# Four graph-attention layers on eight cores: SBUF tiles from fixed sets per stage, or from a table of pages

## The chip, the cores and the metric

The kernel runs on all 8 cores of one Trainium2 chip, the same program on each, each core with its own share of the data. A time is the device time in microseconds (us) of the slowest core. TensorE (PE), VectorE (DVE), ScalarE (ACT), GpSimd (POOL) and SyncE (SP, which only starts transfers here) run their own instruction streams and meet at semaphores.

## The reference

128 graphs of N = 128 nodes with F = 256 features, and one adjacency matrix for all. Four layers follow each other, each on the layer-normalised x and each added to x:

```python
# stage a, layer 0 (units are called a; HID = 512)
h = relu(relu(LN(x)) @ mlp1_w + mlp1_b)
h = elu(gat(h, W_fc, a_fc)) + h         # no mask; elu inside gat too
h = relu(h @ mlp2_w + mlp2_b)
x = x + relu(elu(gat(h, W_hand, a_hand, adj)) + h)     # masked
# stage b1, layer 1: 4-head GAT with adj
x = x + elu(gat4(relu(LN(x)), W, a, adj))
# stage b2, layer 2: q, k, v attention of 4 heads with adj, output projection
x = x + attention(relu(LN(x)), wq, wk, wv, wo, adj)
# stage c, layer 3: h = relu(LN(x)), scores = leaky_relu((h W1)(h W2)^T)
x = x + relu(softmax(scores with adj) @ (h @ W3))
```

gat(h, W, a): hw = h W; scores e[i, j] = leaky_relu(hw[i].a_src + hw[j].a_dst), a softmax over j, and its product with hw.

## The kernel before

Each core has 16 graphs, in 8 units of G = 2. A unit goes through stage a, b1, b2 and c; on every engine the work of one unit for one step is a small function such as `xt(u)` (transposes of the normalised x), `h1(u, j)`, `p(u, 0)` (transposes of the attention of the first gat), `v1`, `m2`, `h2`, `v2`, `y0` (the end of stage a), `bx(u, l)`, `v_l1`, `y_l2` and `x_c`, `g_c`, `h_c`, `s_c`, `p_c`, `y_c` of stage c. A matmul of float32 is three matmuls of a high and a low part (L393 to L395).

The order of these calls on each engine is written out by hand: TensorE's at L655 to L680, ScalarE's at L862 to L900, VectorE's at L1182 to L1232, GpSimd's at L1305 to L1317. Each engine runs down its list, and every function waits for semaphores of the steps ahead of it: `full(name, u)` says that a bank of PSUM is written, `taken(name, u)` that it was read out. The banks are given out by the table `BANK_JOBS` (L16 to L40). On VectorE `a_stats(u)` (L973, L977) and `a_normalise(u)` (L982) make the first layer norm; `dots` (L1022) and `less_max` (L1034) make the attention's scores and their row maxima, `elu_f` is L1053; `y_l2` is L1149, `y_c` L1179, `c_normalise` L982 and `c_stats` L973 on tiles c and c_last. TensorE's `p` is at L404, and `v_l1` at L568.

SBUF: stage a has three sets of tiles, unit u uses set u % 3 (`A_UNITS = 3`, L124 to L141). Stages b1 and b2 have an even and an odd set, and unit 7 a third one ("last") that lies over stage a's memory (L143 to L159). Stage c has one set and a last one for unit 7 (L162 to L167). The functions that write such a tile first wait until the unit that had the set before is done with it: `xt_hi(u)` waits for `a2_f(u - 3)` (L696), `a_normalise(u)` for `out1_split(u - 3)` (L994), `c_normalise(u)` for `y_c(u - 1)` (L1158 to L1161), and so on.

Weights are loaded as float32 and split into high and low parts. Until they are split (`weight_hi` on ScalarE, `weight_lo`, L918, on VectorE) they lie in tiles of stage b, of stage c and in x5, x6 and x7; the adjacency lies in x4. So SP does this at the end of its loads (L360 to L368):

```python
sp.wait_ge(consts_ready, 2)
load_x(UNITS - 4)
for u, name in zip(range(UNITS - 3, UNITS), ("w_q", "w_k", "w_o")):
    sp.wait_ge(w_split, SPLIT[name])
    load_x(u)
```

## Time and profile before

| | us |
|---|---|
| median of three runs | 377.94 (377.45 to 378.15) |
| the profiled execution | 377.17 |
| its span, first to last instruction of the slowest core | 375.4 |

| engine | busy us | share of the span | instructions |
|---|---|---|---|
| TensorE, matmul | 337.2 | 90% | 2536 |
| TensorE, weight load | 304.4 | 81% | 2536 |
| VectorE | 290.2 | 77% | 775 |
| ScalarE | 267.7 | 71% | 772 |
| GpSimd | 115.2 | 31% | 154 |

A share is busy time over the span of the slowest core, here core 5; TensorE's matmul time contains overlaps of neighbours and is no peak rate. All eight cores span 374.1 to 375.4 us, at a mean granted TensorE clock of 0.976 to 0.982 of full speed.

### The profile page before, as it was taken

The page shows a single profiled execution, that of the slowest core. Times are in us where ns is not written, and L with a number is a line of the kernel's source. Part 1 is how long each engine was busy: PE and PEld are TensorE (multiplying, and loading weights), DVE is VectorE, ACT ScalarE, POOL GpSimd, SP SyncE. Part 2 cuts the span into 40 slices and gives each one's busy share as a digit, 9 for nine tenths or more (in the row PEclk, how much of TensorE's full clock was granted, in tenths as well). Part 3 has the DMA queues.
Part 4 walks back from the last instruction along what each step waited for, and adds up shares of the span by engine and source line. Part 5 has one row for each costly group of instructions (what it writes and reads, how often), then busy time and mean ns, then how long its engine had stood idle before and what let it go on. Part 6 is the DMA issues. An engine that isn't in the chain of part 4 may idle for free.

```text
span 375.4 us, 7284 instructions; the slowest of 8 cores (374.1 to 375.4 us)
## 1 busy us (share of the span) xinstructions
PE 337.2 (90%) x2536; PEld 304.4 (81%) x2536; DVE 290.2 (77%) x775; ACT 267.7 (71%) x772; POOL 115.2 (31%) x154
## 2 busy tenths in 40 slices
PE   7698997799979989999999899999899889967874
PEld 7686986788868978898899889888898878856663
DVE  4688998998899599899797996788997858462342
ACT  2647766779759969966978789559959859615333
POOL 2002202061151353525113324144351653340231
PEclk9899899999999999999999999999999999989699
DMA  7885100000000000000000000000000000000001
...
DMA packets 10787, 10.50 MB, mean 28 GB/s; under 512 B 2176, under 2 KB 9728, under 8 KB 10752
## 3 DMA queue, kind: packets, MB, share of 16 engines
...
## 4 chain that ended last, share of the span: by engine, by line
PE 42%; DVE 26%; ACT 23%; issue 4%; POOL 4%; POOLq 0%; DVEq 0%; ACTq 0%
PE bank L393 9%; PE bank L394 8%; PE bank L395 8%; ACT bz_even L802 4%; PE bank L404 4%; ACT bz_odd L802 3%; DVE a_in_hi_float L1022 3%; PE bank L568 2%; PE bank L448 2%; DVE a_in_lo_float L1022 2%; POOL b_rs L1251 2%; PE bank L488 2%; DVE b_st L973 1%; ACT o L706 1%; DVE a_mid_lo L1006 1%
## 5 line engine op out<-in xcount | busy, mean ns | idle before, releaser
L1264 POOL TENSOR_TENSOR az<-az,a_inv 128x256 f32<-128x256 f32 x16 | 10.3, 641 | 70.7 <-DVE a_inv L1038 70.6
L1274 POOL TENSOR_TENSOR bz_even<-bz_even,b_inv 128x512 f32<-128x512 f32 x16 | 17.5, 1091 | 31.6 <-DVE b_inv L1124 21.6
L393 PE MATMUL bank<-fc_w_hi,a_mid_hi 128*128 128x512 f32 x64 | 25.6, 401 | 0.0
L394 PE MATMUL bank<-fc_w_lo,a_mid_hi 128*128 128x512 f32 x64 | 25.0, 390 | 0.0
L395 PE MATMUL bank<-fc_w_hi,a_mid_lo 128*128 128x512 f32 x64 | 25.0, 390 | 0.0
L393 PE MATMUL bank<-a_in_hi,mlp_w_hi 128*128 128x256 f32 x64 | 19.7, 308 | 3.9 <-DVE a_in_lo L1000 3.9
L1274 POOL TENSOR_TENSOR bz_odd<-bz_odd,b_inv 128x512 f32<-128x512 f32 x12 | 13.4, 1124 | 24.4 <-DVE b_inv L1120 21.2
L393 PE MATMUL bank<-a_mid_hi,mlp_w_hi 128*128 128x256 f32 x64 | 18.9, 295 | 1.4 <-DVE a_mid_lo L1058 1.4
L715 ACT ACTIVATE ah<-bank 128x512 f32<-128x512 f32 x16 | 9.7, 605 | 13.3 <-PE bank L395 13.2
L394 PE MATMUL bank<-a_in_lo,mlp_w_hi 128*128 128x256 f32 x64 | 18.7, 292 | 0.0
L395 PE MATMUL bank<-a_in_hi,mlp_w_lo 128*128 128x256 f32 x64 | 18.6, 291 | 0.0
L394 PE MATMUL bank<-a_mid_lo,mlp_w_hi 128*128 128x256 f32 x64 | 18.1, 282 | 0.0
L395 PE MATMUL bank<-a_mid_hi,mlp_w_lo 128*128 128x256 f32 x64 | 18.1, 282 | 0.0
L488 PE MATMUL bank<-apt,ah 128*128 128x128 f32 x128 | 17.5, 289 | 0.2 <-issue 0.2
L706 ACT ACTIVATE o<-bank,mlp_b 128x256 f32<-128x256 f32 x32 | 13.5, 484 | 5.1 <-PE bank L395 4.9
L488 PEld LDWEIGHTS bank<-apt,ah 128*128 128x128 f32 x128 | 16.4, 202 | 0.8 <-issue 0.6
L393 PEld LDWEIGHTS bank<-a_in_hi,mlp_w_hi 128*128 128x128 f32 x64 | 12.9, 201 | 4.6 <-DVE a_in_lo L1000 4.4
L1045 DVE SCALAR_TENSOR_TENSOR o<-bank,o 128x512 f32<-128x512 f32 x24 | 16.3, 681 | 0.0
L1006 DVE TENSOR_TENSOR a_mid_lo<-o,a_mid_hi 128x512 fp32r<-128x512 f32 x16 | 13.2, 836 | 4.0 <-ACT a_mid_hi L711 3.9
L1022 DVE SCALAR_TENSOR_TENSOR a_in_lo_float<-ah,fc_a 128x512 f32<-128x512 f32 x16 | 11.8, 736 | 5.5 <-ACT ah L715 5.3
L1249 POOL TENSOR_TENSOR b_ve<-b_mv,eps_t 128x2 f32<-128x2 f32 x16 | 4.2, 266 | 37.9 <-DVE b_mv L977 37.9
L730 ACT ACTIVATE az<-az,a_max 128x128 f32<-128x128 f32 x32 | 12.7, 402 | 3.8 <-DVE a_max L1034 3.8
...
## 6 DMA issues: line engine op xcount, KB each, us to landing
...
```

Source lines behind the costliest of these rows:

```text
L393: nc.tensor.matmul(psum, lhs[0], rhs[0], start=start, stop=False)
L394: nc.tensor.matmul(psum, lhs[0], rhs[1], start=False, stop=False)
L395: return nc.tensor.matmul(psum, lhs[1], rhs[0], start=False, stop=stop)
L404: last = nc.tensor.transpose(psum[:, i * P:(i + 1) * P], s, ident[:, :])
L488: last = nc.tensor.matmul(psum[:, i * T + g * N:i * T + (g + 1) * N], ah[u % A_UNITS][:, g, c * P:(c + 1) * P], apt[u % A_UNITS][:, g * N: ...
L706: last = nc.scalar.activation(o1[u % A_UNITS][:, m, :], bank("m1", u, j)[:, i * T:(i + 1) * T], ACT.Relu, bias=mlp1_b[:, m:m + 1])
L730: last = nc.scalar.activation(z, z, ACT.Exp, bias=a_max[u % A_UNITS][:, g:g + 1], accum_out=a_sum[u % A_UNITS][:, g:g + 1])
L802: last = nc.scalar.activation(bz[bs(u)][:, g, h * N:(h + 1) * N], src[:, h * N:(h + 1) * N], ACT.Exp, bias=b_max[bs(u)][:, g, h:h + 1], sc ...
L1006: nc.vector.tensor_tensor(a_mid[1][u % A_UNITS][:, r, :], o1[u % A_UNITS][:, r, :], a_mid[0][u % A_UNITS][:, r, :], ALU.subtract).then_inc ...
L1022: last = nc.vector.scalar_tensor_tensor(out=aE(u, k)[:, 0:a.shape[2]], in0=h, scalar=1.0, in1=a[:, k, :], op0=ALU.mult, op1=ALU.mult, accu ...
L1045: nc.vector.scalar_tensor_tensor(out=aR(u, k % 2), in0=bank(name, u, j)[:, :], scalar=0.0, in1=aR(u, k % 2), op0=ALU.max, op1=ALU.add).the ...
L1274: nc.gpsimd.tensor_tensor(z, z, spread(b_inv[bs(u)][:, g, :]), ALU.mult).then_inc(S[f"b{l}_norm"], 1)
```

## The change

All tiles of the units are now tenants of pages. There are 53 pages of 2 KB per partition (128 x 512 float32) and two pairs for the rows of stage b1; `PAGE_TILES` lists for each the tiles that live there one after the other, `w:3:0` being weight 3 in staging, `amid:0:2` part 2 of the tile amid of unit 0. 491 tiles, 436 of which have a tenant ahead of them. `ends` says by which signals a tile's last use is known, and `room` waits for those of the tenant ahead; it stands at the top of each function that writes a tile. It takes the place of the waits on the unit of the same set. There are 303 such waits on ScalarE, 183 on VectorE and 10 on GpSimd, none on TensorE and SP. Small statistics have 48 columns per unit of their own.

Weights and the adjacency have pages of their own for staging, so SP loads x3 to x7 with no wait. These five loads share one semaphore.

`BANK_JOBS` and the orders of TensorE, ScalarE, VectorE and GpSimd are new. The calls in them are the same ones, 316, 402, 431 and 112.

```diff
+PAGE_TILES = (
+    "adj:0:0 bmid:1:0 e:2:0 o1:5:1 cw:1:0 cw:5:0",
+    "w:0:0 ain:2:1 amid:3:3 bpt1:0:0 bz2:0:1 bin1:2:0 wh:3:0 bf:4:0 bin1:5:0 bz2:4:0 bin2:6:1 hd:7:1",
...
+        stat = [sb(f"stat{u}", [P, 48]) for u in range(UNITS)]
+        pages, pages_r = [], []
+        for i in range(len(PAGE_TILES)):
+            pages.append(sb(f"page{i}", [P, W]))
+            pages_r.append(nc.alloc_sbuf_tensor_at(f"page{i}_f32r", [P, W], f32r, offset=nc.sbuf_base - 4 * W))
...
+        def ends(name, u, k):
+            return {
+                "w": lambda: [(w_split, u + 1)], "f": lambda: [(J["fold"].taken, u + 1)], "adj": lambda: [(consts_ready, 2)],
+                "axn": lambda: [full("xt", u)], "ain": lambda: [full("m1", u, 1)], "o1": lambda: [(S["out1_split"], at(u, 2, k))],
...
+                "cxn": lambda: [full("3x", u)], "cin": lambda: [full("3g", u), full("3h", u), (S["c_whole"], at(u, 1, 0))],
...
+        def room(engine, name, u, k=0):
+            tenant = tenants[name, u, k]
+            if tenant:
+                for signal in ends(*tenant):
+                    engine.wait_ge(*signal)
...
-        x_loaded = [sem(f"x{u}_loaded") for u in range(UNITS - 3)]
-        x_loaded += [x_loaded[u] for u in range(3)]
-        X_LOADED = [16] * (UNITS - 3) + [32] * 3
+        x_loaded = [sem(f"x{u}_loaded") for u in range(3)]
+        x_loaded += [sem("x_rest_loaded")] * (UNITS - 3)
+        X_LOADED = [16] * 3 + [16 * (UNITS - 3)] * (UNITS - 3)
...
-                sp.wait_ge(consts_ready, 2)
-                load_x(UNITS - 4)
-
-                for u, name in zip(range(UNITS - 3, UNITS), ("w_q", "w_k", "w_o")):
-                    sp.wait_ge(w_split, SPLIT[name])
+                for u in range(3, UNITS):
                     load_x(u)
...
                 def xt_hi(u):
+                    room(act, "ain", u, 0)
                     act.wait_ge(*full("xt", u))
-                    if u >= A_UNITS:
-                        act.wait_ge(S["a2_f"], at(u - A_UNITS, 1, 0))
```

VectorE's order at the start, before and after:

```diff
-                input_consts(0); dots(0, 0, 1); diag(0, 0); dots(1, 0, 0); less_max(0, 0); a_stats(2); weight_lo(0, 4); inverse(0, 0)
-                weight_lo(0, 5); a_normalise(2); dots(1, 0, 1); weight_lo(0, 6); diag(1, 0); xt_lo(2); elu_u(0, 0); elu_u(0, 1)
+                input_consts(0); dots(0, 0, 1); diag(0, 0); dots(1, 0, 0); a_stats(2); a_stats(3); less_max(0, 0); folded(0, 0)
```

behind which come inverse(0,0), a_stats(4), a_normalise(2), (3) and (4), dots(1,0,1), weight_lo(0,4) and elu_u(0,0). TensorE's at the start (h1(1,1) and fold(0,0) now stand ahead of p(0,0)) and at the end:

```diff
-                warm(0, 0); warm(0, 1); xt(0); m1(0, 0); m1(0, 1); xt(1); m1(1, 0); m1(1, 1); h1(0, 0); h1(0, 1); h1(1, 0); fold(0, 0)
-                s1(0); h1(1, 1); p(0, 0); xt(2); v1(0, 0); v1(0, 1); s1(1); fold(0, 1); m1(2, 0); m1(2, 1); p(1, 0); m2(0, 0); m2(0, 1)
+                warm(0, 0); warm(0, 1); xt(0); m1(0, 0); m1(0, 1); xt(1); m1(1, 0); m1(1, 1); h1(0, 0); h1(0, 1); h1(1, 0); h1(1, 1); s1(0)
+                fold(0, 0); p(0, 0); fold(0, 1); v1(0, 0); v1(0, 1); xt(2); xt(3); xt(4); s1(1); m1(2, 0); m1(2, 1); m2(0, 0); p(1, 0)
...
-                s_c(4); bp(7, 1, 0); bp(7, 1, 1); v_l2(6); v_l1(7); p_c(4); y_l2(6); y_c(4); x_c(5); h_c(5); bx(7, 2); g_c(5); qk(7, "2q")
-                qk(7, "2k"); nodes(7, 2); s_l2(7); s_c(5); bp(7, 2, 0); bp(7, 2, 1); p_c(5); v_l2(7); y_c(5); y_l2(7); x_c(6); h_c(6)
-                x_c(7); g_c(6); g_c(7); s_c(6); s_c(7); h_c(7); p_c(6); p_c(7); y_c(6); y_c(7)
+                bp(7, 1, 1); y_l2(6); v_l1(7); s_c(4); x_c(5); p_c(3); y_c(2); h_c(4); y_c(3); g_c(5); bx(7, 2); p_c(4); x_c(6); s_c(5)
+                qk(7, "2k"); qk(7, "2q"); h_c(5); s_l2(7); nodes(7, 2); y_c(4); p_c(5); g_c(6); y_c(5); bp(7, 2, 0); bp(7, 2, 1); s_c(6)
+                v_l2(7); h_c(6); y_l2(7); p_c(6); y_c(6); x_c(7); g_c(7); h_c(7); s_c(7); p_c(7); y_c(7)
```

and VectorE's at the end:

```diff
-                b_inverse(7, 1, 1); less_max_c(4); inverse_c(4); heads_lo(6); elu(7); y_l2(6); y_c(4); c_normalise(5); c_stats(6)
-                b_stats(7, 2); x_c_lo(5); b_normalise(7, 2); bx_lo(7, 2); v_bias(7); b_max2(7, 0); b_max2(7, 1); b_inverse(7, 2, 0)
+                y_l2(6); c_normalise(5); c_stats(6); elu(7); less_max_c(4); b_stats(7, 2); inverse_c(4); x_c_lo(5); c_normalise(6)
+                b_normalise(7, 2); y_c(2); y_c(3); bx_lo(7, 2); x_c_lo(6); less_max_c(5); inverse_c(5); b_max2(7, 0); b_max2(7, 1)
```

The projections' helpers on TensorE (`project` and others) are given tiles of one page each instead of long ones; their matmuls are the same. Two further stretches of TensorE's order moved: stage a of units 5 to 7 stands earlier, and stage c later (y_c(0) now stands behind y0(7), before it stood behind s2(5)).

## Rows read from the trace of the kernel before

**Rows 1.** The page's first line.
```profile
span 375.4 us, 7284 instructions; the slowest of 8 cores (374.1 to 375.4 us)
```

**Rows 2.** Windows of the slowest core: length, busy us (instructions) by engine, TensorE's granted clock, DMA share, GB/s.
```profile
25.00:50.00 25.00, 23.12 (x142) 20.80 (x141) 22.27 (x68) 17.14 (x41) 4.39 (x6) 0.93 0.38 110
50.00:75.00 25.00, 21.14 (x141) 18.18 (x140) 23.52 (x69) 15.92 (x41) 2.47 (x5) 1.00 0.04 11
...
300.00:325.00 25.00, 23.63 (x211) 21.24 (x209) 15.56 (x45) 19.95 (x66) 11.49 (x15) 1.00 0.04 12
325.00:350.00 25.00, 17.93 (x128) 15.71 (x126) 11.83 (x30) 9.52 (x32) 7.03 (x10) 0.88 0.03 11
```

**Rows 3.** The loads of x3 to x7 on SP: issue ns, first and last start, landing.
```profile
L319 SPq DMA_DIRECT2D x<-in_x x5: 367/368/467, 26.9 to 49.3; - x5
...
DMA to landing us min/median/max: 2.7/2.9/6.8
```

**Rows 4.** VectorE's timeline around 32 us: start, length, line, operation.
```profile
31.11 0.42 DVE L1034 TENSOR_REDUCE a_max<-az 128x2 f32<-128x256 f32 x1
...
32.33 0.15 DVE L977 BATCH_NORM_AGGREGATE a_mv<-a_st 128x2 f32<-128x6 f32 x1
```

**Rows 5.** GpSimd's and TensorE's timelines around 35 us; in brackets idle time and its releaser.
```profile
34.23 0.60 POOL L1264 TENSOR_TENSOR az<-az,a_inv 128x256 f32<-128x256 f32 x1
...
34.98 0.41 PE L404 MATMUL bank<-ident,az 128*128 128x128 f32 x2 [1.81 <-POOL az L1264]
```

**Rows 6.** Short windows of the start, columns as in rows 2.
```profile
25.00:30.00 5.00, 5.00 (x28) 4.30 (x27) 3.85 (x17) 1.20 (x2) 0.00 (x0) 1.00 0.95 294
...
36.00:38.00 2.00, 2.00 (x14) 2.00 (x14) 2.00 (x6) 1.72 (x3) 0.00 (x0) 0.65 0.02 6
38.00:40.00 2.00, 2.00 (x8) 1.82 (x8) 1.35 (x4) 0.92 (x2) 0.00 (x0) 0.50 0.51 131
```

**Rows 7.** TensorE's waits, 75 to 325 us: us in total, times, longest.
```profile
PE bank L514 <- DVE apt L1029: 1.7, 1, 1.7
...
PE bank L404 <- DVE bt_last L982: 1.2, 1, 1.2
...
PE bank L404 <- DVE c L982: 0.6, 2, 0.4
...
PE bank L393 <- DVE c_in_lo L1166: 0.2, 1, 0.2
```

**Rows 8.** The chain that ended last, from 323 us: start, length, what.
```profile
323.77 1.94 PE bank L568 x16
...
327.70 0.69 DVE x L1149
...
329.09 0.75 DVE c L982 x2
...
330.97 0.64 DVE b_st L973 x2
...
339.64 0.12 PE bank L393
...
354.60 0.70 DVE x L1179
...
356.17 0.70 DVE x L1149
...
359.02 1.70 DVE c_last L982 x2
```

**Rows 9.** VectorE's timeline at 52 us and at 99 us, the distance of starts.
```profile
51.76 0.68 DVE L1053 SCALAR_TENSOR_TENSOR o<-a_in_hi_float,o 128x512 f32<-128x512 f32 x1
52.36 0.69 DVE L1053 SCALAR_TENSOR_TENSOR o<-a_in_lo_float,o 128x512 f32<-128x512 f32 x1
...
98.73 0.68 DVE L1045 SCALAR_TENSOR_TENSOR o<-bank,o 128x512 f32<-128x512 f32 x1
99.42 0.69 DVE L1131 SCALAR_TENSOR_TENSOR x<-bank,x 128x512 f32<-128x512 f32 x1
```

More of the change, by code:

```diff
@@ L644, in p_c @@
                     pe.wait_ge(S["c_norm"], at(u, 1, 0))
-                    transposes(psum, [cz(u)[:, g * N:(g + 1) * N] for g in range(G)]).then_inc(J["3p"].full, 1)
+                    transposes(psum, [tile("zc", u)[:, g * N:(g + 1) * N] for g in range(G)]).then_inc(J["3p"].full, 1)
                 def y_c(u):
@@ L1210, in _ @@
-                xt_lo(7); y0(4); b_inverse(2, 2, 0); out1_lo(5, 1); b_inverse(2, 2, 1); m1_lo(7, 0); m2_lo(5); elu(3); less_max(6, 0)
-                b_stats(3, 2); inverse(6, 0); b_stats(4, 1); dots(5, 1, 0); less_max_c(0); dots(5, 1, 1); b_normalise(4, 1); inverse_c(0)
-                b_normalise(3, 2); diag(5, 1); m1_lo(7, 1); heads_lo(2); elu_u(6, 0); bx_lo(3, 2); elu_f(6, 0); elu_u(6, 1); y_l2(2)
-                elu_f(6, 1); out1_lo(6, 0); bx_lo(4, 1); less_max(5, 1); out1_lo(6, 1); y_c(0); inverse(5, 1); c_normalise(1); c_stats(2)
@@ L1222, in _ @@
-                b_normalise(5, 2); b_normalise(6, 1); m2_lo(7); y_l2(4); less_max_c(2); bx_lo(6, 1); bx_lo(5, 2); inverse_c(2)
-                dots(7, 1, 0); dots(7, 1, 1); f_split(6); diag(7, 1); rows_2(6); rows_3(6); less_max(7, 1); inverse(7, 1); b_less_max(6, 0)
-                b_less_max(6, 1); v_bias(5); y_c(2); c_normalise(3); b_inverse(6, 1, 0); b_max2(5, 0); b_max2(5, 1); b_inverse(6, 1, 1)
-                c_stats(4); b_inverse(5, 2, 0); elu_u(7, 2); x_c_lo(3); elu_f(7, 2); b_inverse(5, 2, 1); elu(6); y0(7); b_stats(6, 2)
@@ new lines, in _ @@
+                elu_f(5, 0); elu_f(5, 1); less_max(4, 1); out1_lo(5, 0); elu(2); b_inverse(3, 1, 0); b_stats(2, 2); b_inverse(3, 1, 1)
+                inverse(4, 1); b_normalise(2, 2); dots(6, 0, 1); out1_lo(5, 1); dots(7, 0, 0); bx_lo(2, 2); elu_u(4, 2); heads_lo(1)
+                elu_f(4, 2); diag(6, 0); elu(3); y_l2(1); y0(4); c_stats(1); v_bias(2); b_stats(3, 2); b_stats(4, 1); c_normalise(1)
+                b_normalise(3, 2); b_normalise(4, 1); m2_lo(5); b_max2(2, 0); b_max2(2, 1); x_c_lo(1); bx_lo(4, 1); bx_lo(3, 2)
@@ L1234, in _ @@
+                c_stats(7); y_c(6); c_normalise(7); x_c_lo(7); less_max_c(7); inverse_c(7); y_c(7)
             @block.gpsimd
```

693 lines of the change are left out of this document (348 added, 345 removed), and 97 rows, old and new, of tables (BANK_JOBS, PAGE_TILES).

## The prediction

> **What bounds the kernel now.** I read the page's first lines first. The slowest core spans 375.4 us [rows 1]; the profiled execution took 377.17, so 1.8 us lie beside the span, and it stands 0.8 below the median of 377.94. I make the sum against 377.17 and carry the difference over to the median. 0.2% of this is 0.76 us, about what a measurement of this kernel can tell from no change.
>
> Then the windows, to see which engine has no room where [rows 2]. From 25 to 75 us TensorE works 23.1 and 21.1 of each 25 us, but VectorE is at 22.3 and 23.5: that is where VectorE sets the pace. Later TensorE leads (23.6 of 25 from 300 to 325, where VectorE has 15.6), so it is the bound there. After 325 it falls to 17.9 of 25 and its granted clock to 0.88: what bounds there is the dependent chain of the last units. So three stretches have three limits, and a page table that takes away memory waits can only earn where a memory wait ends last. Third, the queues: SP issues the five loads x3 to x7 between 26.9 and 49.3 us, as the last four wait for staging space; the slowest landed 6.8 us after its issue, the median one 2.9 [rows 3]; the slow ones are the first two, which stand behind the weights. Fourth, TensorE's waits from 75 to 325 us [rows 7], and last the chain that ended last, from 324 us on [rows 8].
>
> **The change part by part.**
>
> *Instructions.* Each engine issues the same set of jobs as before (TensorE 316, ScalarE 402, VectorE 431, GpSimd 112), on the same shapes: nothing is removed and nothing added but waits. 436 tiles take over a page from another, and each writer of such a tile first waits for the end signals of the previous tenant: 303 added waits on ScalarE, 183 on VectorE, 10 on GpSimd. None is on TensorE or SP.
>
> *What a satisfied wait costs.* The trace has no room wait. The nearest rows are the exponential unit's operations at L1053, which wait for two signals and start 0.60 us apart [rows 9]: that is the pace of the engine, so a wait that is already met costs nothing there. L1045 and L1131 at 98.73 and 99.42 start 0.69 apart, 0.09 slower. So 183 waits cost between 0 and 16 us of VectorE (183 x 0.09); and of that only what falls in its own stretch, 25 to 75 us, some 40 waits (3.6 us), is in nobody's shadow. I take 0, by L1053, as both its operations carry the kind of wait that is added, and keep the 3.6 for the range.
>
> *Start: the x loads.* Before, x4 to x7 wait for staging space; now nothing holds them and SP issues all five after the last weight, at 26.9 + 0.5 each. But they share one semaphore, and a_stats(3) waits for all five (80). The queues are full at this time (0.95 busy, 294 GB/s from 25 to 30 us [rows 6]). The second of the loads lands at 27.4 + 6.8 = 34.2; three more of 0.262 MB at 294 GB/s take 0.89 each, so x7 lands at 34.2 + 2.7 = 36.9. VectorE's new order is dots(1,0,0), a_stats(2), a_stats(3), and only then less_max(0,0). In the trace dots(1,0,0) ends at 31.1, where less_max(0,0) starts, and a_stats(2) behind that takes from 31.5 to 32.5 [rows 4], 0.95; so VectorE stands at a_stats(3) at 32.05 and waits until 36.9: 4.9 us. Behind it on VectorE stand less_max(0,0), folded(0,0), inverse(0,0), and so the exp on ScalarE, the norm on GpSimd and the transposes p(0,0) on TensorE: less_max then runs at 36.9 + 0.95 = 37.9, is done at 38.3, exp takes 0.95, the inverse with folded ahead of it 0.5, the norm 0.6 [rows 5], and p(0,0) starts at 40.3 against 34.98 before [rows 5]. What TensorE has besides (fold(0,0)) is short; it idles some 7 us, against 1.81 before [rows 5]. VectorE is the bound here with 1.5 to 2.7 us of slack in 25, so I price this at the whole stall, **+4.9**. Bounds: 0, if the slack of 25 to 75 us (2.7 + 1.5) and the loads that are early later on take it up; and 6.9 (less_max from 31.1 to 38.0) + 1.7 of lost clock, 8.6. The 1.7 comes from this: after the wait of 1.81 us TensorE was granted 0.65 from 36 to 38 and 0.50 from 38 to 40 [rows 5, 6], which is 2 x 0.35 + 2 x 0.50 of full speed lost; it was lost before too, so it counts only if the longer wait loses as much again. The Trainium skill (TensorE: Matmul & The Clock Gate, What's actually happening) says that the gate sets the clock by how busy the array has been of late, and the rows agree; by it 1.7 would come on top of the 4.9, and the sum would be 373.8.
>
> *Middle, 75 to 325 us.* The single set of stage c and the set of the last unit cause waits: TensorE waited on c_normalise (c) 0.6, on c_in_lo 0.2 and on bt_last 1.2 [rows 7]. These tiles now have pages of their own turn, so **-2.0**. All sixteen groups of TensorE's waits there add to 11.5 us, from 1.7 down to 0.2 [rows 7], which is the most that the new order could give; 0 is the least. The new order also takes stage a of units 5 to 7 earlier and stage c later. Summed over TensorE's orders (0.12 us for each matmul of 256 columns [rows 8], 0.23 for 512), the work left behind v_l1(7) grows from 28.2 to 31.2 us. That much less stands before it: v_l1(7), which is bound by TensorE's sum, ends 3.0 x 1.1 (25 us over 22.6 busy, the mean of the first three windows of [rows 2]) = 3.3 us earlier: **-3.3**. Bounds: 0 (if VectorE, whose work left behind elu(7) is 15.7 against 16.5, doesn't follow) and 3.3.
>
> *Tail.* v_l1(7) ended at 325.7 [rows 8] and the span at 375.4: 49.7 us for a remainder of 28.2 us of TensorE's work. What in it is not unit 7's own chain? From 327.1 to 331.0 VectorE does y_l2(6), y_c(4), c_normalise(5) and c_stats(6) ahead of b_stats(7,2): 3.3. From 354.6 to 356.2 y_c(5) and c_normalise(6) stand ahead of y_l2(7): 1.6 [rows 8]. c_normalise(7) takes 1.70 and c_normalise(5), of the same shape, 0.75: 0.9 [rows 8]. Unit 6 runs as a pair with unit 7, its h_c, s_c and y_c each ahead of 7's on TensorE: 1.4 + 0.9 + 0.9, and an estimated 1.8 for g_c and p_c of unit 6 and their evacuations. Sum 10.8, so unit 7 by itself needs 38.9. In the new order y_c(4), y_c(5) and s_c(6) sit between the steps of unit 7, y_c(6) is before x_c(7), and behind y_l2(7) only unit 7 is left (6.5 us of TensorE's work against 10.8). But more of stage c has to fit in: y_c(0) now has 57.8 us of TensorE's work behind it, before 130. I take half, **-5.4**; bounds 0 and -10.8.
>
> Sum: 4.9 - 2.0 - 3.3 - 5.4 = **-5.8**. 377.17 - 5.8 = 371.4 for a profiled execution (span 369.6), and 377.94 - 5.8 = **372.1** for the median.
>
> **The rivals.**
>
> B, *the middle also runs closer* (0.18). With the pages no tile waits for a fixed set: if half of the 11.5 us of waits on TensorE from 75 to 325 vanish and the 50 to 75 us window (3.9 us idle on TensorE) gets 1 to 2 fuller, the time is 372.1 - 5.8 + 2.0 (taken already) - 1.5 = 366.8; with all of them gone it is about 361, and I take 365 for the case. For: many waits, of 0.2 to 1.7 us each. Against: the reasons named in them are VectorE, ScalarE and GpSimd results, not memory. The Trainium skill (Perfetto Trace Analysis, Optimization Strategy) says that a gap that repeats on the engine that should be full can mean too little SBUF or PSUM for the next tile; by it this rival would be the likeliest. Of the gaps here only 2.0 us end in such a tile.
>
> C, *gains and stall cancel* (0.10): tail at its least, -1, and the middle -3.3 with nothing else: 377.9 + 4.9 - 4.3 = 378.5.
>
> D, *the other side: the shared semaphore* (0.22). The mechanism is the stall at a_stats(3): if its price is 8.6 instead of 4.9, because VectorE is late by 6.9 for everything in 32 to 75 us and TensorE runs at half clock, and the later order doesn't earn the tail, the time is 377.9 + 8.6 - 2.0 = 384.5. It decides from where the stall costs more than tail and shift give back (10.7 if all I take is earned, 3.3 if only the shift is). For: VectorE has 1.5 to 2.7 us of room in this stretch. Against: later loads come early, a_stats(4) and a_normalise(3) and (4) are done in the same place, which VectorE then needn't do.
>
> E, *satisfied waits cost* (0.08): 3.6 us to 16 us on VectorE, 376 to 388, about 381.
>
> The forecast itself (0.42): 368 to 376 on its own.
>
> **How the numbers follow.** Faster: the forecast and B, 0.60 in all; of C 0.09 is within 0.2% of before; slower: D, E and a rest of C, 0.31. The range goes down to B's far end (362, all but 0.05) and up to D's middle (384): about 2 in 10 are outside.
>
> **What the profile after would show.** The start: an idle time of VectorE of 4 to 5 us ahead of the L973 of a_stats(3), ended by a DMA of x at about 37, p(0,0) at about 40, and a granted clock of 0.5 to 0.7 from 40 to 44. If the first statistics after 32 us start before 35, the first term is wrong. The shift: v_l1(7)'s last matmul (its L568 rows) at 325.7 + 4.9 - 2.0 - 3.3 = 325.3, then 44.3 us to the end; if there are still 49, the tail earned nothing. In the chain, y_c(4) and c_normalise(5) no longer lie ahead of b_stats(7,2). In the waits of TensorE the groups ended by c and bt_last are gone; gaps of the spacing of DVE's operations from 0.60 to 0.69 would show that the added waits have a price. I'm wrong if the windows from 75 to 325 change by more than 3 us of idle time of TensorE in either direction.

## The result, and the profile after

| | before | after |
|---|---|---|
| median (13 runs each) | 378.64 us | 375.75 us |
| range of these runs | 377.45 to 396.13 | 373.56 to 392.45 |
| the profiled execution | 377.17 | 376.06 |

The ratio of the changed kernel to the one before is 0.9919 (95% interval 0.9898 to 0.9940), which is 3.1 us faster. Left out of it are two executions of the changed kernel, the profiled one among them, and one of the kernel before, in which the cores of one die ran at a lower mean clock than the others and were over 1% longer. What is read below from the profiled execution holds in the other eleven too: the spans of their cores go from 364.7 to 375.3 us, 5.5 to 9.2 us apart within one execution, and not always the same core is the last; in 30 executions of the kernel before, the cores are 1.3 to 4.6 us apart. Forecast were 372.1 against 377.94, 5.8 us: the sign was right, and the gain is about half.

The first line of the page, which answers to [rows 1], and the view by core:

```profile
span 374.3 us, 7656 instructions; the slowest of 8 cores (365.4 to 374.3 us)
```

```profile
core 0: 367.9 us, clock 0.980
core 1: 370.0 us, clock 0.977
core 2: 368.2 us, clock 0.981
core 3: 371.6 us, clock 0.972
core 4: 374.3 us, clock 0.968
core 5: 373.5 us, clock 0.963
core 6: 365.4 us, clock 0.981
core 7: 372.4 us, clock 0.968
```

This is the reading on which all else hangs. In the profiled execution before, eight cores spanned 374.1 to 375.4; now they span 365.4 to 374.3. The same program on the same amount of data takes 9 us more on one core than on another, and the time is that of the slowest. What differs between them is at 32 us. VectorE's timeline on the slowest core (start, length, line, operation; in brackets the idle time and its releaser), where the second row is a_stats(3):

```profile
31.84 0.15 DVE L1034 BATCH_NORM_AGGREGATE stat<-stat 128x2 f32<-128x6 f32 x1
39.90 0.75 DVE L1030 BATCH_NORM_STATS2 stat<-x 128x6 f32<-128x256 f32 x2 [7.91 <-DMA x<-in_x]
...
40.85 0.39 DVE L1092 TENSOR_REDUCE stat<-page 128x2 f32<-128x256 f32 x1
```

and TensorE's, where p(0,0) is the row with 10.75 us of idle time, against 1.81 before [rows 5]:

```profile
31.48 0.95 PE L475 MATMUL bank<-a_right,page 128*128 128x8 f32 x8
43.19 0.66 PE L427 MATMUL bank<-ident,page 128*128 128x128 f32 x2 [10.75 <-POOL page L1320]
```

On the fastest core, core 6, the same wait of VectorE is 0.2 us. Over the cores, read from the trace of each:

| core | last of x3 to x7 landed | wait at a_stats(3) | p(0,0) starts | v_l1(7) ends | from there to the end | span |
|---|---|---|---|---|---|---|
| 6 | 32.2 | 0.2 | 35.8 | 318.7 | 46.7 | 365.4 |
| 0 | 35.2 | 3.8 | 38.5 | 321.0 | 47.0 | 367.9 |
| 2 | 35.3 | 3.3 | 38.6 | 321.2 | 46.9 | 368.2 |
| 1 | 37.0 | 5.5 | 40.3 | 323.3 | 46.7 | 370.0 |
| 3 | 37.5 | 5.5 | 40.8 | 324.3 | 47.3 | 371.6 |
| 7 | 38.5 | 6.5 | 41.8 | 325.1 | 47.4 | 372.4 |
| 5 | 39.5 | 6.3 | 42.8 | 326.2 | 47.3 | 373.5 |
| 4 | 39.9 | 7.9 | 43.2 | 326.9 | 47.4 | 374.3 |
| before, all | 50.0 to 52.2 | none | 33.9 to 35.8 | 323.3 to 325.7 | 49.5 to 51.0 | 374.1 to 375.4 |

A straight line through spans and waits has the slope 1.23 and reaches 364.4 at no wait. So by this estimate the change is worth 10.7 us without the wait (375.1, the middle of the cores before, less 364.4), and the wait gives 9.7 of them back on the slowest core (7.9 x 1.23).

The price over 1 doesn't arise at the wait. Between the fastest core and the slowest, whose waits differ by 7.7 us, p(0,0) is 7.4 us later, v_l1(7) another 0.8, and the end another 0.7. These last two go with the granted clock. From p(0,0) to the end of v_l1(7) it takes 282.5 to 283.0 us on cores 0, 1, 2 and 6, and 283.3 to 283.7 on cores 3, 4, 5 and 7, and the mean clock from 236 to 250 us is 1.00 on the first four and 0.88 on the others. The same stretch of work on core 4 and on core 6 (columns as in rows 2):

```profile
242.00:248.00 6.00, 4.68 (x26) 4.26 (x26) 4.58 (x9) 4.29 (x11) 2.99 (x3) 0.72 0.00 0
```

```profile
234.00:240.00 6.00, 4.29 (x36) 3.70 (x34) 6.00 (x11) 4.25 (x12) 3.96 (x4) 1.00 0.00 0
```

Behind v_l1(7), too, the four cores of the second group take longer (47.3 to 47.4 us against 46.7 to 47.0). Why the clock falls there on some cores and not on others was not tested. So the 1.23 belongs to this execution: the same line through the cores of the runs below has the slope 0.95 (each wait twice), 1.07 (tail of before), 1.46 (own semaphores) and 1.50 (the wait put into the kernel before), and for the first three it reaches 366.1, 364.8 and 364.8 at no wait.

The stretches, by the windows of the slowest core after (columns as in rows 2):

```profile
25.00:50.00 25.00, 14.25 (x76) 12.31 (x74) 14.09 (x56) 8.40 (x20) 3.53 (x7) 0.80 0.49 144
50.00:75.00 25.00, 24.70 (x174) 22.68 (x173) 23.41 (x53) 19.87 (x48) 1.60 (x2) 1.00 0.01 2
...
300.00:325.00 25.00, 23.96 (x212) 21.80 (x212) 18.35 (x47) 22.42 (x81) 13.18 (x17) 1.00 0.07 22
325.00:350.00 25.00, 24.28 (x203) 22.54 (x203) 15.55 (x38) 13.97 (x44) 9.57 (x12) 1.00 0.13 44
350.00:376.00 26.00, 13.39 (x79) 11.17 (x75) 6.12 (x16) 5.78 (x16) 3.39 (x5) 0.77 0.06 21
```

Against [rows 2]: 25 to 50 us lost 8.9 us of TensorE's busy time, 50 to 75 won 3.6, 325 to 350 won 6.4. In the list of TensorE's waits from 75 to 325 us (us in total, times, longest) every tile is now called page, so it can't tell whether the waits for stage c's single set and for the last unit's set are gone; its first group is ended by L1039, the line of every normalise. All groups add to 10.4 us against 11.5 [rows 7]:

```profile
PE bank L427 <- DVE page L1039: 4.7, 9, 1.0
PE bank L550 <- DVE page L1087: 1.7, 2, 0.9
```

### The profile page after: what moved, and what is told of

Same layout as the page of the kernel before. It is cut to its first block, busy times and chain, and to the rows that moved or that the text cites. A ratio compares the mean times of both kernels' runs of the same rounds, so it can differ in the third digit from the quotient of the medians.

```text
span 374.3 us, 7656 instructions; the slowest of 8 cores (365.4 to 374.3 us)
## 1 busy us (share of the span) xinstructions
PE 334.7 (89%) x2536; PEld 304.6 (81%) x2536; DVE 290.9 (78%) x779; ACT 264.5 (71%) x776; POOL 111.3 (30%) x154
## 4 chain that ended last, share of the span: by engine, by line
PE 48%; DVE 23%; ACT 8%; SPq 8%; issue 8%; DMA 2%; POOL 1%; DVEq 0%; POOLq 0%; ACTq 0%
PE bank L416 9%; PE bank L418 8%; PE bank L417 8%; PE bank L427 7%; DVE page L1039 5%; PE bank L604 3%; SPq L356 3%; ACT page L851 2%; PE bank L639 2%; DMA x<-in_x 2%; DVE page L1080 2%; DVE stat L1030 2%; PE bank L524 2%; SPq L349 2%; DVE page L1104 2%
## 5 line engine op out<-in xcount | busy, mean ns | idle before, releaser
L427 PE MATMUL bank<-ident,page 128*128 128x128 f32 x336 | 48.7, 283 | 22.4 <-POOL page L1320 11.3
L427 PEld LDWEIGHTS bank<-ident,page 128*128 128x128 f32 x336 | 38.8, 145 | 27.9 <-issue 26.2
L1330 POOL TENSOR_TENSOR page<-page,stat 128x512 f32<-128x512 f32 x32 | 34.3, 1075 | 61.0 <-DVE stat L1176 31.0
L416 PE MATMUL bank<-page_f32r,mlp_w_hi 128*128 128x256 f32 x128 | 37.7, 294 | 3.2 <-DVE page_f32r L1055 3.1
L417 PE MATMUL bank<-page_f32r,mlp_w_hi 128*128 128x256 f32 x128 | 36.2, 282 | 0.0
L418 PE MATMUL bank<-page_f32r,mlp_w_lo 128*128 128x256 f32 x128 | 36.2, 282 | 0.0
L1039 DVE TENSOR_SCALAR page<-x,stat 128x256 f32<-128x256 f32 x64 | 33.1, 569 | 3.1 <-POOL stat L1307 2.9
L416 PEld LDWEIGHTS bank<-page_f32r,mlp_w_hi 128*128 128x128 f32 x128 | 24.4, 191 | 4.3 <-DVE page_f32r L1055 3.6
L416 PE MATMUL bank<-fc_w_hi,page_f32r 128*128 128x512 f32 x64 | 26.3, 411 | 1.6 <-DVE fc_w_lo L975 1.4
L851 ACT ACTIVATE page<-page,stat 128x128 f32<-128x128 f32 x64 | 24.9, 408 | 0.9 <-DVE stat L1167 0.7
L1320 POOL TENSOR_TENSOR page<-page,stat 128x256 f32<-128x256 f32 x16 | 10.7, 671 | 49.2 <-DVE stat L1096 49.2
L418 PE MATMUL bank<-fc_w_hi,page_f32r 128*128 128x512 f32 x64 | 25.1, 392 | 0.0
L417 PE MATMUL bank<-fc_w_lo,page_f32r 128*128 128x512 f32 x64 | 25.0, 390 | 0.0
L417 PEld LDWEIGHTS bank<-page_f32r,mlp_w_hi 128*128 128x128 f32 x128 | 24.5, 191 | 0.1
L1307 POOL TENSOR_TENSOR stat<-stat,pow_t 128x2 f32<-128x2 f32 x32 | 23.4, 731 | 2.5
L769 ACT ACTIVATE page<-page,stat 128x128 f32<-128x128 f32 x32 | 12.7, 410 | 9.2 <-DVE stat L1092 9.2
```

Source lines behind the costliest of these rows:

```text
L416: nc.tensor.matmul(psum, lhs[0], rhs[0], start=start, stop=False)
L417: nc.tensor.matmul(psum, lhs[0], rhs[1], start=False, stop=False)
L418: return nc.tensor.matmul(psum, lhs[1], rhs[0], start=False, stop=stop)
L427: last = nc.tensor.transpose(psum[:, i * P:(i + 1) * P], s, ident[:, :])
L769: last = nc.scalar.activation(z, z, ACT.Exp, bias=row_max(u)[:, g:g + 1], accum_out=row_sum(u)[:, g:g + 1])
L851: last = nc.scalar.activation(z[:, h * N:(h + 1) * N], src[:, h * N:(h + 1) * N], ACT.Exp, bias=row_max(u)[:, g * HEADS + h:g * HEADS + h ...
```

## The experiments

Each kernel was timed in three rounds beside the kernel before; a ratio is to that, and a time is the median of the executions that the ratio uses. The sets of rounds ran on different chips, so kernels are compared by their ratios. I had three theories. The first, for the size of the whole: a core's end is set by when its loads land, at 1.2 us for 1. The second, for where the 10.7 us come from: the fourth unit's earlier start, which the three sets forbade. The third, for the tail: the place of unit 6's stage c.

**The statistics later.** On VectorE a_stats(3) and a_stats(4) go behind elu_f(0,1), and what depends on them follows:

```diff
-... dots(1, 0, 0); a_stats(2); a_stats(3); less_max(0, 0); ... inverse(0, 0); a_stats(4); a_normalise(2); a_normalise(3); a_normalise(4); ...
+... dots(1, 0, 0); a_stats(2); less_max(0, 0); ... inverse(0, 0); a_normalise(2); ...
+... elu_f(0, 1); a_stats(3); a_stats(4); out1_lo(0, 0); inverse(1, 0); a_normalise(3); a_normalise(4); ...
```

> The changed kernel with a_stats(3), a_stats(4) moved on VectorE from ahead of less_max(0,0) to behind elu_f(0,1), some 10 us later, a_normalise(3) and (4), xt(3) and xt(4) and their followers moved behind them; nothing else. Theory 1 (the wait for the x loads at a_stats(3), 0.2 us on the fastest core and 7.9 on the slowest, sets each core's end): no such wait, p(0,0) at 34 to 36 us on all cores, all spans near that of the core that did not wait, 365.4, and at most 2 us apart; time about 367, 0.972 of before. Theory 2 (the stall is filled by work that was ready and the rest of the core's lateness comes from slower transfers in general): spans still 365 to 374, time 372 or more.

Measured: 374.12 us, 0.9896 (0.9867 to 0.9926). The wait is gone and p(0,0) is at 34.8 to 36.3 us on every core, behind 2.85 us of idle time on each, but the spans still go from 366.1 to 373.3. Neither theory as written. On the slowest core a second place waits for the queue. In TensorE's timeline there, the second row is fold(0,1), which needs the last weight of the queue:

```profile
36.30 0.66 PE L427 MATMUL bank<-ident,page 128*128 128x128 f32 x2 [2.85 <-POOL page L1314]
37.72 3.75 PE L475 MATMUL bank<-page 128*128 128x256 f32 x8 [0.76 <-DMA page<-in_w_1T]
41.26 0.98 PE L524 MATMUL bank<-page 128*128 128x128 f32 x4
```

That wait is 0.76 us and shows on this core alone, so it doesn't make the spread. The fold takes 3.75 us in place of 1.9, at the low clock, and v1(0,0) stands behind it. The spans go with this clock and not with the landing: on core 2 the last weight landed at 32.7 and the span is 372.5, on core 6 it landed at 33.1 and the span is 366.1. Their windows, core 2 first:

```profile
35.00:42.00 7.00, 6.00 (x23) 5.31 (x24) 2.83 (x8) 2.12 (x5) 0.70 (x1) 0.54 0.01 4
```

```profile
35.00:42.00 7.00, 5.29 (x34) 4.53 (x35) 5.10 (x14) 4.05 (x10) 0.61 (x1) 1.00 0.10 34
```

Cores 1, 5 and 6 kept 1.00 in this window and ended v_l1(7) at 320.3 to 320.5, the other five had 0.51 to 0.76 and ended it at 322.5 to 325.9. And the new place costs by itself: on all cores TensorE now waits 2.5 us for a_normalise(3) at 47 to 51 us. So the move is a poor cure, and the test by itself says little of the theory.

**Semaphores of their own.** x3 and x4 no longer share one with x5 to x7:

```diff
-x_loaded += [sem("x_rest_loaded")] * (UNITS - 3)
-X_LOADED = [16] * 3 + [16 * (UNITS - 3)] * (UNITS - 3)
+x_loaded += [sem("x3_loaded"), sem("x4_loaded")] + [sem("x_rest_loaded")] * (UNITS - 5)
+X_LOADED = [16] * 5 + [16 * (UNITS - 5)] * (UNITS - 5)
```

> The changed kernel with semaphores of their own for x3 and x4, so that a_stats(3) waits for x3 alone; x5 to x7 still share one. To pay for them w_q shares one with w_k and w_o with w_h3. On the profiled run x3 landed 2.7 to 5.1 us ahead of the last of the five (35.1 against 39.9 on the slowest core). Theory 1: the wait of each core shrinks to its x3's landing less 32.05 us, 3.0 on the slowest, and the slowest span by 1.1 times the 4.8 us of difference: about 369, time 371. Theory 2 (the lateness is of the queue, not of the shared semaphore): p(0,0) starts no earlier than 40 on the slowest core, as the weights' share now comes late, time 374 or more.

Measured: 371.4 us, 0.9833 (0.9785 to 0.9881). As theory 1 has it, 371. The wait at a_stats(3) is 4.5 us on the slowest core, where x3 landed at 38.1 (35.1 in the changed kernel, from which I had 3.0), and p(0,0) is at 41.4; elsewhere p(0,0) is at 35.0 to 37.9. The spans are 364.0 to 372.3, their order nearly that of the landings.

**The wait put into the kernel before.** a_stats(2) and a_stats(3) go ahead of less_max(0,0), with no page in play:

```diff
-... dots(1, 0, 0); less_max(0, 0); a_stats(2); ... inverse(1, 0); a_stats(3); out1_lo(0, 0); ...
+... dots(1, 0, 0); a_stats(2); a_stats(3); less_max(0, 0); ... inverse(1, 0); out1_lo(0, 0); ...
```

> The kernel before, with a_stats(2) and a_stats(3) moved on VectorE to directly behind dots(1,0,0), ahead of less_max(0,0), as in the changed kernel; a_stats(3) waits for x3 alone, which landed between 30.1 and 35.8 us over the cores. Theory 1 (a wait there is paid by the span at 1.1 for 1): no cost on cores whose x3 lands by 32, up to 3.8 x 1.1 = 4.2 us on the slowest; time 380 to 382, and the spans of the cores, within 1.3 us before, spread to 4 us. Theory 2 (the kernel before has slack there): time and spread as before.

Measured: 382.4 us, 1.0111 (1.0070 to 1.0152). Its view by core:

```profile
core 0: 379.6 us, clock 0.972
core 1: 378.4 us, clock 0.972
core 2: 376.6 us, clock 0.977
core 3: 378.4 us, clock 0.972
core 4: 374.9 us, clock 0.980
core 5: 381.8 us, clock 0.969
core 6: 376.8 us, clock 0.976
core 7: 377.5 us, clock 0.977
```

Core 4's x3 landed at 29.5 and it is as fast as before; core 5's landed at 36.1, it waited 3.7 us and is 6.9 us slower than core 4. Not all of the 6.9 is the price of the wait: 1.5 stood ahead of it (a_stats(2) started at 31.4 against 29.9), and 1.7 came behind v_l1(7) (51.0 us against 49.3), where core 2, which did not wait, took 51.0 as well. The three cores that did not wait (2, 4 and 6) span 374.9 to 376.8, the five that waited 1.5 to 3.7 us span 377.5 to 381.8. Over the four executions counted, the cores are 3.1 to 6.9 us apart, against 1.3 to 4.6 in those of the kernel before. This is the clean test: one move of two calls makes the kernel before depend on the landing, and costs 1.1%.

**The fold later.** On top of the own semaphores, fold(0,1) goes from behind p(0,0) to behind s1(1):

```diff
-fold(0, 0); p(0, 0); fold(0, 1); v1(0, 0); v1(0, 1); xt(2); xt(3); xt(4); s1(1); m1(2, 0)
+fold(0, 0); p(0, 0); v1(0, 0); v1(0, 1); xt(2); xt(3); xt(4); s1(1); fold(0, 1); m1(2, 0)
```

> The kernel with own semaphores for x3 and x4, and on TensorE fold(0,1), which needs the last two weights of the queue, moved from directly behind p(0,0) to behind s1(1). In the run with a_stats(3) later, p(0,0) stood at 34.8 to 36.3 us on all cores and the spans still went from 366.1 to 373.3, in step with the landing of the last weight (33.1 and 37.6). Theory 1 (fold(0,1) is a second place that waits for the queue: v1(0,0) stands behind it, and a late core also has fold and v1 at the low clock): v1(0,0) follows p(0,0) at once and 1.9 to 3.5 us earlier, the span 1.5 to 3 us shorter, time 368 to 370. Theory 2 (with x3 late, p(0,0) is late enough that the last weight has landed): fold(0,1) costs only its own 1.9 us, which is done later anyway, and the time stays at 371 to 372.

Measured: 372.50 us, 0.9832 (0.9791 to 0.9874). No difference to 0.9833, as theory 2 has it: while p(0,0) is itself late, the last weight has landed by then.

**x3 and x4 ahead of the last weights.** On top of this kernel, the place in the queue:

```diff
-for i in range(5, len(w_plan)):
+load_weight(5)
+load_weight(6)
+load_x(3)
+load_x(4)
+for i in range(7, len(w_plan)):
     load_weight(i)
 load_fold(1)
-for u in range(3, UNITS):
+for u in range(5, UNITS):
     load_x(u)
```

> The kernel of the run with fold(0,1) later, and x3 and x4 loaded ahead of w_v, w_o, w_h3 and the second fold, whose bytes then come behind; on ScalarE weight_hi of w_o and w_h3 goes behind pt(0,0), since they land later. Theory 1 (a core's end is set by the landing of what VectorE and TensorE wait for at 32 to 40 us, and nothing else differs between cores): x3 lands 4 us earlier, by 32 to 34 on the slowest core, no core waits over 2 us for it, all spans at 364 to 367, time 366 to 368, 0.970 of before. Theory 2 (cores also differ by what comes later, such as their clock or phase): spans from 364 to 371, time 370 or more.

Measured: 369.09 us, 0.9763 (0.9712 to 0.9814); repeated, unchanged, in a later set:

> The kernel with x3 and x4 ahead of the last weights again, unchanged, beside the two built on it, to compare on the same chip: 368 to 370 us.

368.64 us, 0.9749 (0.9725 to 0.9772). In the first, x3 landed at 27.1 to 31.7, no core waited for it, p(0,0) came at 35.0 to 36.3, and the spans were 363.8 to 367.4, five of them within 0.6 us of the 364.4 that the line of the first section gave for no wait. Theory 1 holds, but for its "nothing else differs": what is left of the spread goes with the clock. In the second, cores 0, 2, 4 and 7 ended v_l1(7) at 318.5 to 318.8 and spanned 366.0 to 366.3, the others ended it at 316.6 to 317.2 and spanned 364.0 to 365.7. Their clocks differ from 40 to 42 us, core 2 first and then core 3:

```profile
40.00:42.00 2.00, 2.00 (x11) 2.00 (x11) 1.61 (x5) 0.74 (x2) 0.00 (x0) 0.50 0.00 0
```

```profile
40.00:42.00 2.00, 2.00 (x16) 1.90 (x15) 1.71 (x6) 2.00 (x5) 0.00 (x0) 1.00 0.00 0
```

**All five ahead, one semaphore kept.** The changed kernel with the shared semaphore, and the five loads behind w_k; fold(0,1) and the halves of the last weights on ScalarE later:

```diff
 load_weight(5)
 load_weight(6)
+for u in range(3, UNITS):
+    load_x(u)
 for i in range(7, len(w_plan)):
```

> The changed kernel with its one semaphore for x3 to x7 kept, but all five loaded ahead of w_v, w_o, w_h3 and the second fold; the halves of these on ScalarE go behind pt(0,0) and fold(0,1) on TensorE behind s1(1), since they land later. Theory 1 (what costs is where the loads stand in the queue): the last of the five lands 3 us behind the place that x3 had with x3 and x4 first (28 to 31 us), at 31 to 35; most cores wait under 1 us at a_stats(3), spans 364 to 368, time 368 to 371. Theory 2 (waiting for all five is what costs, wherever they stand): a wait of over 3 us on most cores, time 372 or more.

Measured: 371.02 us, 0.9809 (0.9776 to 0.9841), the upper edge of theory 1. The last of the five landed at 29.5 to 33.6; six cores waited at most 1.2 us and had spans of 363.9 to 365.8, and the two with 33.1 and 33.6 waited 1.9 us and had 366.2 and 368.5. Most of the cost was the place in the queue (0.9919 to 0.9809). The rest, to 0.9749 and 0.9763 with x3 and x4 alone ahead, goes with waiting for all five, though the last weights stand elsewhere in the two kernels as well.

**Each room wait twice.**

```diff
-for signal in ends(*tenant):
+for signal in ends(*tenant) * 2:
     engine.wait_ge(*signal)
```

> The changed kernel with each wait of room issued twice on the same signal, 496 calls with one to three waits each more; nothing else. Theory 1 (a wait that is met costs nothing on VectorE or ScalarE): time within 0.5 us of the changed kernel's. Theory 2 (each costs 0.03 to 0.09 us): the second copy costs VectorE 5 to 16 us and ScalarE more, of which the stretches where they are full pass on at least 3: time 3 to 10 us over the changed kernel's.

Measured: 375.85 us, 0.9927 (0.9895 to 0.9960), as the changed kernel. But the profile has only 75 instructions more (7731), where 496 calls and more were doubled, so nearly all of the copies seem to have fallen away in the compiled program, and the run tells little. What answers the question is the spacing of the instructions in the changed kernel, over its eight cores. From the start of one of VectorE's scalar_tensor_tensor operations on 128x512 to the start of its next operation, the shortest tenth lies at or below 0.598 us with no wait instruction between (752 pairs), 0.599 with one (344) and 0.599 with two (40). Behind ScalarE's activations of 128x512 it is 0.477 us in all three cases (888, 968 and 104 pairs). A wait that is met costs neither engine time here.

This run also shows the clock's part by itself. On its cores 5 and 7 the last load landed at 39.1 and 39.0 us. Core 5's clock fell once more, to 0.57 from 244 to 248 us, and core 7's stayed at 1.00; v_l1(7) ended at 326.5 and 325.4, and the spans are 374.1 and 372.5.

**The tail of before.** All of stage c of unit 6 behind y_l2(7), as a pair with unit 7:

```diff
-... bp(7, 2, 1); s_c(6); v_l2(7); h_c(6); y_l2(7); p_c(6); y_c(6); x_c(7); g_c(7); h_c(7); s_c(7); p_c(7); y_c(7)
+... bp(7, 2, 1); v_l2(7); y_l2(7); x_c(6); h_c(6); x_c(7); g_c(6); g_c(7); s_c(6); s_c(7); h_c(7); p_c(6); p_c(7); y_c(6); y_c(7)
```

> The changed kernel with the tail of the kernel before: all of stage c of unit 6 is put behind y_l2(7) again and runs as a pair with unit 7 (on TensorE, ScalarE, VectorE and GpSimd). Theory 1 (the shorter tail, 47.4 us from the end of v_l1(7) against 49.7, comes from the place of unit 6's stage c): the tail is 49.5 to 51, the time 2 to 4 us over the changed kernel's. Theory 2 (it comes from stage c of units 4 and 5, which sits between unit 7's steps in both): the tail stays within 0.7 us of 47.4.

Measured: 374.87 us, 0.9905 (0.9875 to 0.9935), the same as the changed kernel. From the end of v_l1(7) to the end it takes 45.8 to 47.0 us, against 46.7 to 47.4. My theory of the tail falls. The tail in its two halves, cut at the end of VectorE's y_l2(7), the middle of the eight cores:

| kernel | v_l1(7) to y_l2(7) | y_l2(7) to the end |
|---|---|---|
| before | 31.2 | 18.4 |
| changed | 27.5 | 19.6 |
| changed, tail of before | 27.1 | 19.7 |

The gain is in the first half, and the second is longer by 1.2 in the changed kernel although unit 6 no longer stands in it. Part of the gain is the clock: from 326 to 356 us the kernel before was granted 0.62 to 0.90 in four of six windows of 5 us, and the other two had 1.00 in all six. Theory 2, the place of stage c of units 4 and 5, fits this run, but no run moves these units alone.

**Unit 3 held back.** On the kernel with x3 and x4 ahead, m1(3,*) goes from ahead of m2(1,0) to behind y0(0) and h1(3,*) behind m1(4,1):

```diff
-... h2(0); m1(3, 0); m2(1, 0); m2(1, 1); m1(3, 1); ... p(0, 1); h1(3, 0); v2(0); h1(3, 1); s1(2); s2(1); y0(0); m1(4, 0); m1(4, 1); s1(3)
+... h2(0); m2(1, 0); m2(1, 1); ... p(0, 1); v2(0); s1(2); s2(1); y0(0); m1(3, 0); m1(3, 1); m1(4, 0); m1(4, 1); h1(3, 0); h1(3, 1); s1(3)
```

> The kernel with x3 and x4 loaded ahead of the last weights, and unit 3 held back as the three sets of the kernel before held it: m1(3,*) moved on TensorE from ahead of m2(1,0) to behind y0(0), h1(3,*) behind m1(4,1), the functions of ScalarE and VectorE with them. Before, the fourth unit's first evacuation ran at 72.7 us, straight after the elu that freed unit 0's set (71.9); in the changed kernel it ran at 42.8. Theory 1 (the changed kernel's gain ahead of v_l1(7), 7 us on a core that does not wait for its loads, is mostly this unit's start in the stretch from 50 to 75 us, where TensorE's busy time rose from 21.2 to 24.8 of 25): v_l1(7) ends 2 to 4 us later than without the hold (316.9 in the middle of the cores), time 371 to 373. Theory 2 (it is the order of the later stages): v_l1(7) within 1 us, time 368 to 370.

Measured: 375.57 us, 0.9927 (0.9910 to 0.9944), 6.9 us over its base. v_l1(7) ends at 324.1 to 325.8, where the kernel before had it (323.3 to 325.7), and the tail is unchanged. The same window and core of the two, first with the hold, then without:

```profile
50.00:75.00 25.00, 21.73 (x148) 19.15 (x148) 20.23 (x59) 15.11 (x36) 1.50 (x3) 1.00 0.00 1
```

```profile
50.00:75.00 25.00, 25.00 (x164) 22.71 (x164) 21.67 (x59) 16.10 (x36) 0.61 (x1) 1.00 0.00 1
```

What is held back shows in ScalarE's timelines, first the kernel before, then core 6 of the changed one (units 2, 3 and 4 together):

```profile
72.70 0.60 ACT L698 ACTIVATE a_in_hi<-bank 128x512 fp32r<-128x512 f32 x1
```

```profile
42.83 1.57 ACT L734 ACTIVATE page_f32r<-bank 128x512 fp32r<-128x512 f32 x3
```

The gain ahead of v_l1(7) goes away with the early start of unit 3, and more than I expected of it: more than unit 3 can be worth, since the work that moved behind v_l1(7) is still behind it. Of the 7 us, 3.3 are TensorE's time in the window above. The hold also delays units that share the order behind it, and makes a stall that the kernel before hasn't (there TensorE's only wait from 75 to 100 us is 0.7). TensorE on the same core, with a granted clock of 0.73 and 0.50 in the two windows of 2 us from 84 to 88, where its base has 1.00:

```profile
84.20 0.67 PE L516 MATMUL bank<-page,ones 128*128 128x256 f32 x2 [2.76 <-DVE page L1091]
```

So the changed order needs unit 3 early, and how much of the gain is unit 3 alone stays open.

**Fillers in the tail.** On the kernel with x3 and x4 ahead, matmuls of the identity into a free bank ahead of x_c(7) and behind it:

```diff
+def fill(u, n):
+    pe.wait_ge(*taken("2v", u))
+    for _ in range(n):
+        nc.tensor.matmul(bank("3s", u)[:, 0:P], ident[:, :], ident[:, :], start=True, stop=True)
...
-y_c(6); x_c(7); g_c(7)
+y_c(6); fill(7, 8); x_c(7); fill(7, 8); g_c(7)
```

> The kernel with x3 and x4 ahead of the last weights, and 8 matmuls of the identity into a bank that is free, ahead of x_c(7) and again behind it; they write nothing that is read. In the changed kernel TensorE waits 1.9 and 1.7 us there and does g_c(7) and the first of h_c(7) at 0.21 us a matmul in place of 0.12, the granted clock being 0.63 and 0.68; the stretch from the end of y_l2(7) takes 19.6 to 20.1 us against 18.4 before. Theory 1 (unit 7 alone leaves TensorE idle and its clock falls): the clock stays at 1.00 there, the stretch falls by 1.5 to 2 to about 18.2, time 367 to 368. Theory 2 (VectorE and the others bound this stretch, or the fillers stand in the way): the stretch stays at 19.5 or more.

Measured: 366.47 us, 0.9691 (0.9673 to 0.9708), against 0.9749 for its base. TensorE's rows of that place in the base: it waits 1.88 and 1.66 us, and the matmuls then start 0.21 us apart, against 0.12 before it stopped:

```profile
342.76 0.28 PE L425 MATMUL bank<-o_w_hi,page_f32r 128*128 128x256 f32 x1
342.88 0.38 PE L434 MATMUL bank<-ident,page 128*128 128x128 f32 x2
...
346.81 1.09 PE L434 MATMUL bank<-ident,page 128*128 128x128 f32 x4 [1.88 <-DVE page L1043]
349.56 0.55 PE L423 MATMUL bank<-page_f32r,bil_w_hi 128*128 128x256 f32 x1 [1.66 <-DVE page_f32r L1226]
...
350.13 0.41 PE L425 MATMUL bank<-page_f32r,bil_w_lo 128*128 128x256 f32 x1
350.34 0.41 PE L423 MATMUL bank<-page_f32r,bil_w_hi 128*128 128x256 f32 x1
```

With the fillers the granted clock is whole there (the columns of rows 2; slowest core), where the base, on its slowest core, has 0.87 and 0.50:

```profile
346.00:351.00 5.00, 4.90 (x38) 4.64 (x39) 2.96 (x9) 0.60 (x1) 0.89 (x2) 1.00 0.17 56
351.00:356.00 5.00, 4.40 (x37) 4.12 (x35) 0.21 (x2) 1.58 (x3) 1.29 (x1) 1.00 0.00 0
```

and the stretch from y_l2(7) to the end falls from 20.0 to 18.8 us, in the middle of the cores. Theory 1 holds, with 1.2 us of the 1.5 to 2 that it gave. The ratio fell by more, 2.2 us; in the profiled execution one core was still at 0.50 from 40 to 42 us, and in that of its base four at 0.50 to 0.53, which the fillers have no part in. This is the fastest kernel of the study: 0.9691 of the kernel before, against 0.9919 of the change.

**Fillers at the start too.**

```diff
-fold(0, 0); p(0, 0)
+fold(0, 0); fill(0, 14); p(0, 0)
```

> The kernel with fillers at the tail, and 14 more matmuls of the identity on TensorE directly ahead of p(0,0), where it waits 2.8 us and then runs v1(0,0) at half the clock (granted 0.50 from 36 to 38 us, 0.76 to 0.50 to 40). Theory 1 (the low clock there delays v1(0,*) and all that follows): the clock stays at 1.00, v1 is done about 1.5 us earlier and v_l1(7) ends 1 to 2 us earlier than 316.8, time 365. Theory 2 (VectorE is the bound from here to 75 us and takes the gain): v_l1(7) and the time stay within 0.5 us (366.5).

(They write into the bank of fold(0,1).) Measured: 367.40 us, 0.9716 (0.9681 to 0.9751). No further gain in the time. The clock is 1.00 from 34 to 40 us, and v_l1(7) ends at 316.8, the same middle as without: theory 2 by its numbers. Its reason, that VectorE takes the gain, is not shown. Six cores span 362.4 to 362.9 us, where all eight span 362.8 to 364.4 without these fillers; the other two, 5 and 7, span 365.6 and 365.3, and on these the clock was down again from 236 to 242 us, at 0.72 against 1.00 on the six.

## Why the prediction was wrong, point by point

The steps, against the profile after and the runs.

*The wait at a_stats(3), +4.9: this is the step that failed.* The mechanism was right, and so was its place, down to the 32.05 us at which VectorE would stand there (31.99 measured). The size was not: 7.9 us on the slowest core, with a price of 1.23 for 1, so +9.7 by the line over the cores. Two things were off in it. I took the landing of the loads from one core, the one with the longest span before. There the last weight landed at 32.3 us, but in the same execution it landed at 29.4 on core 0 and at 35.1 on core 1; nobody waited for it for long, so it didn't show in any span. Once a wait hangs on the landing, the latest of eight draws sets the time: the last load at 32.2 to 39.9, where I had put 36.9. Much of this is there when the loads are issued: I had them at 26.9 to 28.9, and SP issued them at 21.7 to 25.7 us on core 6 and at 28.1 to 31.9 on core 4. And I priced the wait at 1 for 1, while the cores show 1.23 (0.95 to 1.5 in the other runs), and core 5 of the kernel before with the wait put in 5.4 us for 3.7 (6.9 less the 1.5 that stood ahead).

The surplus isn't the clock part that I had in mind, the one that "counts only if the longer wait loses as much again". The granted clock was 0.65 and 0.50 in two windows of 2 us before [rows 6]. After, it is 0.62 from 36 to 38, 0.50 from 38 to 46 and 0.82 to 48 on the slowest core, and 0.57 from 34 to 36, 0.50 to 40 and 0.72 to 42 on the fastest. But the slowest stood still until 43.2 and did 3.5 us of its work at 0.50, the fastest stood until 35.8 and did 5.3. The longer wait lost less of TensorE's work to the clock, and p(0,0) was late by the wait alone (7.4 us for 7.7). The surplus came later, 0.8 us by v_l1(7) and 0.7 behind it, where the clock fell once more on four cores. The Trainium skill (TensorE: Matmul & The Clock Gate, What's actually happening) has the clock follow the array's recent activity, and these rows agree: on the slowest core the engine had stood still for 10.75 us. The 1.7 us on top that the prediction took from it did not come at this place. With the upper bound that I gave for this step (8.6) the sum would have been 375.8, where 375.75 was measured.

*Satisfied waits, 0: right.* VectorE's distances are 0.60 us with none, one or two wait instructions between, and ScalarE's, which got most of the waits, 0.48. Rival E is out.

*Middle, -2.0, and shift, -3.3.* Together -5.3 forecast; a core without the wait shows 318.7 against 325.0 at v_l1(7), -6.3 with p(0,0) 0.9 later than the middle of before. The size is near, the reason for the -2.0 was not. The sum of all waits from 75 to 325 us fell by 1.1 us only, whether or not the ones that I named are gone. Outside the shift, which no run tests by itself, the gain was made in 50 to 75 us, where TensorE's busy time rose by 3.6, and the early start of unit 3 goes with it: before, its first evacuation ran at 72.70, straight behind the elu that freed unit 0's set, and after at 42.8; held back, this window lost 3.3, and more was lost behind it. The prediction had VectorE set the pace in this window (23.5 of 25); it is as busy after (23.4), so its being full was not what held TensorE. No wait list names this. TensorE stood for a_mid_lo, for az, for a_in_lo of units 0 to 2, since the order had no work of unit 3 to give it in between: a limit of memory that was written into the order and appears as waits for other engines. I had half of it in rival B, which bet on this window ("1 to 2 fuller") and on the waits behind it. The Trainium skill (Perfetto Trace Analysis, Optimization Strategy) says that gaps that repeat can mean too little SBUF; here the window agrees with it (24.7 of 25 us busy against 21.1), and my sentence that "only 2.0 us end in such a tile" was the wrong test, as the tile that is missing is not the one waited for.

*The tail, -5.4: half right.* It is 47.1 us against 49.7 (the middle of the cores), -2.6. I had counted the 3.0 us of TensorE's work that moved behind v_l1(7) as a gain at the shift and had not charged them to the tail; with them charged the term is -5.4 + 3.0 = -2.4, close to the -2.6. By the same count the idle time of TensorE in the tail fell by 5.6 (from 49.7 - 28.2 to 47.1 - 31.2); in the trace, which has matmuls at the low clock as busy for longer, it fell by 3.0, from 14.6 us to 11.6. The reason that I gave for a good part of it, unit 6's pair, is refuted by the tail of before in the changed kernel, which takes the same time. What unit 6 gave up in the second half seems to come back in the clock: unit 7 by itself leaves TensorE idle, and the fillers show that the low clock was worth 1.2 us there. What shortened the first half by 3.7 us is open: a fuller clock in it is a part.

*The sum.* Forecast without the wait: -10.7. Measured: 375.1 to 364.4, -10.7. That they agree is luck in the parts (the middle was too small, the tail too large), but it leaves the wait as the one term by which the time was missed: 10.7 - 4.9 = 5.8 forecast, and 10.7 - 9.7 = 1.0 in the profiled execution (its spans give 375.4 - 374.3 = 1.1). The measured 10.7 is an estimate, from the line over the cores; with x3 and x4 ahead of the last weights, the ratio of 0.9749 is 9.5 us. Over all timed runs it is 3.1, as the latest landing is not always this late.

*The rivals.* C, gains and stall cancel, at 378.5, is the nearest in mechanism for the profiled execution: its stall with its gains. D, which bet on this stall, had its price at 8.6, near the 9.7, and decided "from where the stall costs more than tail and shift give back", 10.7; it stayed just short of that.
